# GpSimd takes part of the embedding, a reordered turn of the recurrence, and the last rows of a layer normalised one stage later

## The edit

GpSimd adds the positions, beta and alpha for q = 4 to 7. In a turn, the placing of the next rows is put ahead of the mixing, and the affine step behind the division. In turn 0 ScalarE takes the guess of the inverse before the second projection. The last two q of each layer (the rows handed to the experts) are normalised and stored in the dispatch stage. Dispatch and slot table share one block, twice.

```diff
+        BY_POOL = 4
...
+            def pool_place(q):
+                pool.wait_ge(rows_in[q], 16 * HT)
+                lo = q * HT * D
+                pool.tensor_tensor(h[:, lo:lo + HT * D], h[:, lo:lo + HT * D], pos_sb[:, (q % 2) * HT * D:(q % 2 + 1) * HT * D],
+                                   ALU.add).then_inc(pool_placed, 1)
+
+            def pool_scale(q):
+                pool.wait_ge(z_ready, q + 1)
+                hq = h[:, q * HT * D:(q + 1) * HT * D].rearrange("p (n d) -> p n d", d=D)
+                spread = lambda v: v[:, :].unsqueeze(1).to_broadcast([P, HT, D])
+                pool.tensor_tensor(hq, hq, spread(beta_all), ALU.add).then_inc(pool_beta, 1)
+                pool.wait_ge(pool_beta, q - BY_POOL + 1)
+                pool.tensor_tensor(hq, hq, spread(alpha_all), ALU.mult).then_inc(pool_affine, 1)
+
+            for q in range(BY_POOL, HQ):
+                pool_place(q)
+            for q in range(BY_POOL, HQ):
+                pool_scale(q)
...
@@ the turns on ScalarE
+                if b == 0:
+                    guess_inverse(b, 0)
                 take_projected(b, 1, 1)
-                guess_inverse(b, 0)
+                if b > 0:
+                    guess_inverse(b, 0)
                 take_projected(b, 1, 2)
...
             take_logits("M", B - 1, gated_logits)
-            for q in (HQ - 2, HQ - 1):
-                normalise_router(q)
...
@@ VectorE
             def place(q):
-                dve.wait_ge(rows_in[q], 16 * HT)
...
+                if q >= BY_POOL:
+                    dve.wait_ge(pool_placed, q - BY_POOL + 1)
+                else:
...
             def affine(q):
-                dve.wait_ge(z_ready, q + 1)
...
+                if q >= BY_POOL:
+                    dve.wait_ge(pool_affine, q - BY_POOL + 1)
+                else:
...
+                if b < B - 2:
+                    place(2 * b + 4)
+                    place(2 * b + 5)
                 if b < B - 1:
                     mix_in(b + 1, 0)
                     mix_in(b + 1, 1)
-                if b < B - 2:
-                    place(2 * b + 4)
-                    place(2 * b + 5)
                 recurrence(b, 1)
                 if b < B - 2:
                     scale_y(2 * b + 4)
                     scale_y(2 * b + 5)
                 sums(b, 1)
+                divide(b, 1)
                 if b < B - 2:
                     affine(2 * b + 4)
                     affine(2 * b + 5)
-                divide(b, 1)
-                if b < B - 2:
                     scale_h(2 * b + 4)
                     scale_h(2 * b + 5)
...
+def normalise_last(act, st, rows_stored, ready):
...
+    for q in (2 * B - 2, 2 * B - 1):
+        act.wait_ge(rows_stored[q - 4], 16)
+        for n in range(q * HT, (q + 1) * HT):
+            at = (n % (4 * HT)) * D
+            last = act.activation(xn[:, at:at + D], h[:, n * D:(n + 1) * D], ACT.Identity, scale=rstd[:, n:n + 1], bias=off[:, n:n + 1])
+        last.then_inc(ready, 1)
...
+def store_last(sp, st, rows_dram, rows_stored, ready):
...
@@ dispatch_top2
         def _(sp):
+            store_last(sp, st, rows_dram, rows_stored, last_ready)
             load_experts(sp, st, w1, w2, experts_in)
...
         def _(act):
+            normalise_last(act, st, rows_stored, last_ready)
             act.wait_ge(dif_ready, 1)
...
@@ attention_out
-            for q in range(HQ):
+            for q in range(HQ - 2):
                 sp.wait_ge(xn_ready, q + 1)
...
@@ tower
-            dispatch_top2(nc, st, TILES0, a["L0_ffn_W1"], a["L0_ffn_W2"], experts0_in)
-            slot_table(nc, st, "s0", 2, TILES0)
+            with ExitStack() as ctx:
+                tables = [dispatch_top2(nc, st, ctx, TILES0, xn0, rows0_stored, a["L0_ffn_W1"], a["L0_ffn_W2"], experts0_in),
+                          slot_table(nc, st, ctx, "s0", 2, TILES0)]
+                block = ctx.enter_context(nc.Block())
+                for programs in tables:
+                    programs(block)
...
```

More of the change, by code:

```diff
@@ L119, in front @@
         h_stats, h_mv, h_log, h_rstd, h_off = (small("h_" + x, n) for x, n in (("stats", HT * 6), ("mv", NT * 2), ("log", NT), ("rstd", NT), ("off", NT)))
-        r_stats, r_mv, r_log, r_rstd, r_off = (small("r_" + x, n) for x, n in (("stats", HT * 6), ("mv", NT * 2), ("log", NT), ("rstd", NT), ("off", NT)))
+        r_stats, r_mv, r_log = (small("r_" + x, n) for x, n in (("stats", HT * 6), ("mv", NT * 2), ("log", NT)))
+        r_rstd, r_off = st["rstd"], st["off"]
         y_log = small("y_log", NT)
@@ L159, in front @@
         out_ready, added = sem("fr_out"), sem("fr_added")
+        pool_placed, pool_beta, pool_affine = (sem("fr_pool_" + x) for x in ("placed", "beta", "affine"))
+        BY_POOL = 4
         block = ctx.enter_context(nc.Block())
@@ L246, in _ @@
             pool.wait_ge(ident_made, 2)
+            pool.wait_ge(pos_in, 16)
+            pool.wait_ge(affine_in, 32)
+            def pool_place(q):
[14 more added lines that the diff above has]
+                pool_scale(q)
         ZEROED = 2 * C + 6
@@ L549, in place @@
             def place(q):
-                dve.wait_ge(rows_in[q], 16 * HT)
-                lo = q * HT * D
-                s.step(dve.tensor_tensor(h[:, lo:lo + HT * D], h[:, lo:lo + HT * D], pos_sb[:, (q % 2) * HT * D:(q % 2 + 1) * HT * D], ALU.add))
+                if q >= BY_POOL:
+                    dve.wait_ge(pool_placed, q - BY_POOL + 1)
+                else:
+                    dve.wait_ge(rows_in[q], 16 * HT)
+                    lo = q * HT * D
+                    s.step(dve.tensor_tensor(h[:, lo:lo + HT * D], h[:, lo:lo + HT * D], pos_sb[:, (q % 2) * HT * D:(q % 2 + 1) * HT * D], ALU.add))
                 statistics(q, y_stats, y_mv, y_stat)
@@ L567, in affine @@
             def affine(q):
-                dve.wait_ge(z_ready, q + 1)
[L569 to L572, removed]
+                if q >= BY_POOL:
+                    dve.wait_ge(pool_affine, q - BY_POOL + 1)
+                else:
+                    dve.wait_ge(z_ready, q + 1)
+                    hq = h[:, q * HT * D:(q + 1) * HT * D].rearrange("p (n d) -> p n d", d=D)
+                    spread = lambda v: v[:, :].unsqueeze(1).to_broadcast([P, HT, D])
+                    s.step(dve.tensor_tensor(hq, hq, spread(beta_all), ALU.add))
+                    s.step(dve.tensor_tensor(hq, hq, spread(alpha_all), ALU.mult))
                 statistics(q, h_stats, h_mv, h_stat)
@@ L775, in routing_tables, with slot_table, programs @@
     return t
-def slot_table(nc, st, tag, choices, n_slot_tiles):
+def slot_table(nc, st, ctx, tag, choices, n_slot_tiles):
     pos, number, slot_rows = st["pos"], st["number"], st["slot_rows"]
[L781 to L801, removed]
+    sb, pb, sem = allocators(nc, ctx)
+    W, J, R, F = choices * NT, n_slot_tiles, 16, 4
+    FREE = R // F
+    pos_i = sb(tag + "_pos_i", [P, W], I32)
+    part_i = sb(tag + "_part_i", [P, 2 * W], I32)
+    low = sb(tag + "_low", [P, W], F32)
+    high = sb(tag + "_high", [P, W], F32)
+    at_low = sb(tag + "_at_low", [P, R * P], BF16)
+    at_high = sb(tag + "_at_high", [P, R * J], BF16)
+    places = sb(tag + "_places", [P, R * 2 * J], BF16)
+    empty = sb(tag + "_empty", [P, J], F32)
+    row = sb(tag + "_row", [P, J], F32)
+    row_i = sb(tag + "_row_i", [P, J], I32)
+    ps = pb(tag + "_ps", [P, CHUNK], F32)
+    own = sem(tag + "_own")
+    high_marked = sem(tag + "_high_marked")
+    low_marked = sem(tag + "_low_marked")
+    numbered = sem(tag + "_numbered")
+    placed = sem(tag + "_placed")
+    def programs(block):
         @block.vector
@@ L853, in _ @@
                 last.then_inc(placed, 1)
-def dispatch_top2(nc, st, n_slot_tiles, w1, w2, experts_in):
-    logits, gates, pos = (st[k] for k in ("logits", "gates", "pos"))
[L859 to L878, removed]
+    return programs
@@ new lines, in normalise_last @@
+def normalise_last(act, st, rows_stored, ready):
+    h, xn, rstd, off = (st[x] for x in ("h", "xn_out", "rstd", "off"))
+    HT = TB // 2
+    for q in (2 * B - 2, 2 * B - 1):
[5 more added lines that the diff above has]
+def store_last(sp, st, rows_dram, rows_stored, ready):
+    for q in (2 * B - 2, 2 * B - 1):
+        sp.wait_ge(ready, q - 2 * B + 3)
+        at = (q % 4) * (TB // 2) * D
+        sp.dma_start(rows_dram[q * (S // 2):(q + 1) * (S // 2), 0:D].rearrange("(n p) d -> p n d", p=P),
+                     st["xn_out"][:, at:at + TB // 2 * D].rearrange("p (n d) -> p n d", d=D)).then_inc(rows_stored[q], 16)
@@ new lines, in dispatch_top2, with programs @@
+def dispatch_top2(nc, st, ctx, n_slot_tiles, rows_dram, rows_stored, w1, w2, experts_in):
+    logits, gates, pos = (st[k] for k in ("logits", "gates", "pos"))
+    sb, pb, sem = allocators(nc, ctx)
+    t = routing_tables(sb, "d0", st)
+    rev = st["rev"][:, :]
+    vals2 = sb("d0_vals2", [P, NT * E], F32)[:, :]
+    eq = sb("d0_eq", [P, NT * E], F32)[:, :]
+    oh1 = sb("d0_oh1", [P, NT * E], F32)[:, :]
```

(60 more changed lines are left out.)

## What the kernel has to compute

```python
h = _L0_tok_ref(x, emb, alpha, beta)      # y = emb[x] + pos; alpha * ((y - mean) / sigma + beta)
h = h + _L0_attn_ref(_layernorm(h), ...)  # RWKV: K, V, R projections, a scan over time, output projection
h = h + _L0_ffn_ref(_layernorm(h), ...)   # mixture of 8 experts, top 2 of each token
h = h + _L1_attn_ref(_layernorm(h), ...)  # 16 heads, softmax
h = h + _L1_ffn_ref(_layernorm(h), ...)   # 8 experts, each takes its best 512 tokens
...
def step(carry, kv_t):                    # the scan of _L0_attn_ref
    aa, bb, pp = carry
    kt, vt = kv_t
    ww = U + kt
    p = jnp.maximum(pp, ww)
    e1 = jnp.exp(pp - p)
    e2 = jnp.exp(ww - p)
    y = (e1 * aa + e2 * vt) / (e1 * bb + e2)
    ...
```

## Where the time went without the edit

| | |
|---|---|
| time, median of 3 runs | 1881.72 us (1880.21 to 1885.21) |
| the profiled execution | 1872.91 us, span 1871.3 us |
| front | 0 to 350.9 us |
| dispatch 0 and slot table 0 | 352.6 to about 391 us |
| attention_out ends, dispatch 1 begins | 1632.3, 1633.6 us |
| slot table 1, first gather of the last experts | 1695.0, 1707.3 us |
| 110 to 165 us: VectorE, TensorE, ScalarE, GpSimd busy | 52.3, 47.1, 26.0, 0 us |

### One profiled run, no edit

How to read it: one execution, slowest core, us unless ns; L and a number is a source line. 1 busy time by engine, 2 the same in 40 slices (tenths; PEclk the granted TensorE clock), 3 DMA queues, 4 the chain that set the end, 5 groups by cost and what they waited for, 6 DMA issues and landing times. The chain is left out here.

```text
span 1871.3 us, 29905 instructions
## 1 busy us (share of the span) xinstructions
PE 1569.9 (84%) x8456; PEld 853.0 (46%) x8457; DVE 1265.0 (68%) x2502; ACT 1024.1 (55%) x1516; POOL 378.7 (20%) x643
## 2 busy tenths in 40 slices
PE   2857788269999957988999999999999999615997
PEld 1434445159999944442333233233233321504996
DVE  6798979744444443647888888888788881674221
ACT  4444455254444435654777677677677779403442
POOL 7000000025555530001111111111111110002553
PEclk9978789569999979997999999999999999856999
DMA  5000000522222247560232233233222313593332
GB/s 147 3 1 23 0 23 23 178 96 71 70 70 70 70 123 195 130 136 20 55 60 54 50 60 54 51 58 54 50 54 59 54 51 119 153 259 49 108 104 71
DMA packets 89523, 144.00 MB, mean 77 GB/s; under 512 B 23780, under 2 KB 49124, under 8 KB 89220
## 3 DMA queue, kind: packets, MB, share of 16 engines
q1 hardware_dynamic: 71224, 87.61, 20.9%
q0 software_dynamic: 18160, 54.70, 9.4%
HBM read 87.98 MB, written 48.25 MB: 73 GB/s over the span
## 5 line engine op out<-in xcount | busy, mean ns | idle before, releaser
L1978 DVE TENSOR_REDUCE mx<-at_pr 128x2 f32<-128x512 f32 x960 | 607.9, 686 | 92.2 <-PE at_pr L1866 92.0
L1945 ACT ACTIVATE at_ex<-at_pk 128x1024 f32<-128x1024 f32 x512 | 496.4, 1021 | 187.1 <-PE at_pk L1880 183.3
L1866 PE MATMUL at_pr<-at_k,at_q 96*128 96x512 bf16 x960 | 333.5, 388 | 13.5 <-issue 8.9
L1880 PE MATMUL at_pk<-at_q,at_k 108*128 108x512 bf16 x1024 | 305.5, 381 | 0.9 <-ACT at_ex L1945 0.2
L1890 PE MATMUL at_pv<-at_ex,at_v 128*32 128x512 f32 x2048 | 273.7, 606 | 0.6 <-ACT at_ex L1945 0.6
L1053 PE MATMUL x_ph<-x_xt,x_w_now 128*128 128x128 f32 x1760 | 217.8, 278 | 0.0
L1866 PEld LDWEIGHTS at_pr<-at_k,at_q 96*128 96x128 bf16 x960 | 95.3, 99 | 256.3 <-DVE mx L1978 151.2
L1053 PEld LDWEIGHTS x_ph<-x_xt,x_w_now 128*128 128x128 f32 x1760 | 208.8, 195 | 0.1
L1062 PE MATMUL x_py<-l_w_sb,x_hidt 128*128 x880 | 208.1, 380 | 0.0
L1062 PEld LDWEIGHTS x_py<-l_w_sb,x_hidt 128*128 128x128 f32 x880 | 159.0, 191 | 17.3 <-issue 0.4
L275 PE MATMUL fr_pp<-fr_xt,fr_folded 128*128 128x512 f32 x256 | 119.2, 626 | 46.8 <-ACT fr_kvr L435 46.8
(11 more groups left out here) (312 smaller groups left out, 1850.7 us busy)
## 6 DMA issues: line engine op xcount, KB each, us to landing
l_w_sb<-in_L_ffn_W SPq DMA_DIRECT2D x32, 512.0 KB, 9.7
qk_groups<-qk_parts SPq DMA_DIRECT2D x32, 384.0 KB, 4.6
at_q<-qk_groups SPq DMA_DIRECT2D x96, 128.0 KB, 4.0
at_k<-qk_groups SPq DMA_DIRECT2D x96, 128.0 KB, 6.3
contexts<-at_raw POOLq DMA_DIRECT2D x31, 256.0 KB, 4.3
c_y<-y POOLq DMA_DIRECT2D x14, 512.0 KB, 6.0
at_v<-v_all SPq DMA_DIRECT2D x16, 272.0 KB, 7.5
xn<-xn_out SPq DMA_DIRECT2D x8, 512.0 KB, 2.9
```

Of the source, the lines that this page charges most:

```text
L1866: pe.matmul(ps_r[:, r * CHUNK:(r + 1) * CHUNK], qs[u][0:QROWS, j * S + t * P:j * S + (t + 1) * P], ks[u][0:QROWS, j * S + half * CHUNK:j * ...
L1880: last = pe.matmul(ps_k[:, j * CHUNK:(j + 1) * CHUNK], ks[u][:, j * S + kt * P:j * S + (kt + 1) * P], qs[u][:, j * S + half * CHUNK:j * S ...
L1945: act.activation(ex[:, at:at + 2 * CHUNK], ps_k[:, pair * 2 * CHUNK:(pair + 1) * 2 * CHUNK], ACT.Exp).then_inc(exp_done, 1)
L1978: dve.tensor_reduce(mx[:, to:to + 2], ps_r[:, r * CHUNK:(r + 1) * CHUNK] .rearrange("p (k c) -> p k c", c=KEYS), AX_X, ALU.max).then_inc(m ...
```

## On the chip

Run time went down by 1.2%.

The changed kernel takes 1858.65 us (median of 4 executions, 1853.2 to 1864.14) against 1881.68 us before (1880.21 to 1885.21): a ratio of 0.9875, with a 95% interval of 0.9843 to 0.9907, so 23 us less by the medians. The two profiled executions have spans of 1871.3 and 1851.6 us, 19.7 us apart.

The account below looks back on a forecast made before the run. It took the first stage as bound by a loop of VectorE's half turns and TensorE's and ScalarE's projections. Front 6.5, borders 3.0 and 2.5, dispatch 1 2 us sum to 14, less 1.3: 1869 us, range 1862 to 1877.

Parts of the forecast that it names:

- the statistics behind the division, with a wait for their root, give that back: Turn 0, behind the division on VectorE: statistics and a wait for their root use up the 3.4 us the division gains.
- The forecast for the front: First stage, turns of the recurrence on VectorE, TensorE and ScalarE: about 6.5 us less in all.
- 6.2 and 2.5 us: Front: the recurrence behind turn 0's mixing starts 6.2 us earlier; in turn 1 the additions bring 2.5 us.
- something over 1 us: Turn 1 of the front: this much is lost where ScalarE comes late.
- the mixing waits for the turned rows, so placing ahead of it is free: Turn 0: mixing stays at 88.56, 3.8 us of statistics move ahead of the wait, the following recurrence starts 6.2 us earlier.
- 1.3 us for additions that hold up VectorE: Deduction for twelve GpSimd additions holding VectorE up where both add; most was to fall into 5.4 us of waiting.
- a blocking of 29 us without slack: Way to a slower kernel: GpSimd's twelve additions block VectorE for their whole length, time 1897 us; slower had chance 0.04.
- the 3.4 us that the division was to gain: Turn 0: without the beta and alpha additions the division comes 3.4 us earlier, limited by the inverse, ready at 126.3.
- 3.0 us at the first: Border between front and dispatch 0: 3.0 us of 4.72 us go, mostly spent behind a normalisation of 4.04 us.
- 2.5 us at the slot table: Border ahead of the slot table: the gap of 2.56 us goes, a gain of 2.5 us.
- the second dispatch: Dispatch 1: about 3.4 of 4.93 us go, but experts wait for the 19.86 us store of the gates: 2 us.

## Afterwards

### Why the prediction was wrong

It forecast 1869 us, with 1862 to 1877 as the range, and 1858.65 us was measured. The direction was right; the gain was mis-sized, in the front and around the dispatch stages.

**Main cause of the measured outcome.** In the traces the front of the kernel ended 11.3 us earlier (336.52 against 347.86 us on VectorE), and the borders around the two dispatch stages gave 8 us; together 19.3 of the 19.7 us between the two spans. In the front it was the new order and GpSimd together. With the order alone (all additions on VectorE) the front ended at 346.7 us, 1.2 us earlier than before; with GpSimd alone (the old order) at 353.1 us, 5.2 us later; with both, 11.3 us earlier. A second trace moved the end of the old front to 351.6 us and of the new one to 338.3 us, so the 8 to 10 us between both together and the order alone are larger than this spread of 1.8 to 3.75 us, and the 1.2 us are not.

A turn of the recurrence goes on when the later of two things has happened. One starts at the gated product of the turn before (the end of its division): TensorE and ScalarE then do the output, projections and transposes, and the last turned rows were there 34.3 us later in the kernel before and 32.7 us in the changed one. The other starts where VectorE begins the next recurrence: ScalarE must do its exponentials before it takes TensorE's projections. The order moves the division ahead and shortens the first. The additions on GpSimd shorten what stands between the division and the next recurrence, the second. In the kernel before, the first was the later one: ScalarE had done its exponentials at 143.9 us and idled 5.44 us for TensorE's projection. With the order alone the second was, and TensorE idled 5.94 us for ScalarE. In the changed kernel the two meet: ScalarE takes the projection at 140.9 us, right behind the exponentials, and TensorE, which can go on with it, does so at 142.1 us without idling. ScalarE's line before, and then after:

```profile
149.33 0.60 ACT L435 ACTIVATE fr_kvr<-fr_pp 128x512 f32<-128x512 f32 x1 [5.44 <-PE fr_pp L275]
```

```profile
140.86 0.59 ACT L460 ACTIVATE fr_kvr<-fr_pp 128x512 f32<-128x512 f32 x1
```

In a second trace of the same front ScalarE idled 3.00 us there, so how well they meet changes from one execution to the next.

How much of the time is the front's is less sure than the traces make it. The whole kernel took 1865.48 us with the dispatch part alone (13.5 us less than before, between 9.2 and 18.1), 1861.21 us with the order added to it, 1873.08 us with GpSimd's additions added instead, and 1858.65 us with both. The times show that GpSimd alone costs time, and that the best is both together. They do not settle how much GpSimd adds to the order: 2.6 us by the medians, 6.5 us by the spans.

**Step that failed: "the statistics behind the division, with a wait for their root, give that back".** At the next recurrence they do: in turn 0 the gated product came 7.1 us earlier, the recurrence behind it only 2.9 us. But the time of the front does not follow from that place. The second recurrence of turn 1 came 10.7 us earlier and the gated product of turn 1 11.4 us; from there to the second recurrence of turn 2 both kernels took 41.7 us, so this gain went through whole. The prediction had only the second way by which a turn goes on, and let everything that VectorE does behind the division delay the next turn. With the statistics put back ahead of the division, and nothing else changed, the next recurrence started within 0.9 us of the same place, and the front still ended 14.0 us later, the kernel at 1867.38 us. The forecast for the front was 6.5 us; 11.3 were measured. Its own terms for the front do not make 6.5 either: 6.2 and 2.5 us, less "something over 1 us", are up to 7.7.

**What the prediction did not have: TensorE's clock in the loop.** The stretch behind the gated product begins with 64 small matmuls. Over the traces of all runs they took 10.6 us at a granted clock of 1.00 where TensorE had not idled ahead of them, and 16.5 us at 0.63 after 6.03 and 6.09 us of idling. In between the idle time does not order them: 12.3 us at 0.86 after 1.80 us in the changed kernel, but 15.5 us at 0.67 after 1.06 us in a second trace of the same front; 13.9 us at 0.75 after 3.04 us in the kernel before, but 15.6 us at 0.67 after 1.57 us in its second trace. The levels are 2.4 GHz (1.00) and 1.2 GHz (0.50). So the clock made a difference of up to 5.9 us over these 64, and it is not shown that the earlier gated product itself bought a better one.

**Step that held: the mixing waits for the turned rows, so placing ahead of it is free.** Forecast: the recurrence behind it 6.2 us earlier; measured 6.4 us (93.92 against 100.28). The reason was in part another: with the position additions left on VectorE and the new order it started at 93.80, so the order has all of it and their removal nothing. ScalarE's earlier guess gave part of the room: the gated product ahead of it was ready at 82.9 us instead of 85.5. That edit had no run of its own.

**The cost of sharing.** The prediction took off 1.3 us for additions that hold up VectorE, and had a blocking of 29 us without slack as its way to a slower kernel. The blocking is real and complete: in turn 0 four of VectorE's instructions took 12.4 us instead of 4.4 us, 8.0 us, more than the 7.6 us of the six additions (with their gaps) that left VectorE in that turn, and its busy time rose from 1265.0 to 1270.5 us. This agrees with the Trainium skill, page "SBUF — State Buffer", section "SBUF: two separate sides", where the port pair that VectorE and GpSimd share is an exclusive lock held for the whole instruction. The slack was there, though: VectorE used to be 5.4 us early for the inverse, and now is about 1.3 us late for it. From the second recurrence to its gated product turns 0 and 1 took 32.4 us each, and 30.5 and 31.1 us in the same order with the additions on VectorE. So about 3.3 us of the 16 us came through. Of the 3.4 us that the division was to gain on its recurrence in turn 0, 0.7 us were left (from 29.4 to 28.7 us). The reason why most of it would not hurt was right; the price was 3.3 us, where 1.3 had been taken off.

**The borders.** Forecast 3.0 us at the first, 2.5 us at the slot table; measured 3.4 and 2.3 us, of which 0.4 us were lost again before the experts started. What the prediction did not see is that the two edits lean on each other: with the late normalisation kept and only the two blocks restored, the slot table began 7.9 us later, since SyncE's sixteen loads now stand behind two stores and the border came 0.86 us after the last of them.

**Second step that failed: the second dispatch.** Forecast 2 us, because the store of the gates would stand behind stores and loads that start later. Measured: the border gave 3.9 us (4.93 to 1.00), and the first gather of the last experts came 4.5 us earlier relative to the end of the attention. SyncE had issued its last load at 1662.9 us, 3.7 us before the gates were ready, and their store took 19.27 us instead of 19.86.

**The sum.** Front 6.5 forecast and 11.3 measured, first border and slot table 5.5 and 5.2 (up to the experts' start), second dispatch 2 and 4.5, deduction 1.3 and none beyond the front, and 1.4 us lost again from the start of the first experts to the end of the attention and in the last experts, where the change does nothing: 12.7 forecast, 19.7 measured by the spans. The medians say 23 us. Two profiles of the kernel before differ by 2.8 us in span and by 3.75 us in the front alone, and the unchanged stretch from the first experts to the second dispatch took anything from 1234.8 to 1247.7 us over the traces, so single traces do not carry the last 3 us.

### What to carry to other kernels

Where a loop runs over several engines, list all ways by which one turn releases the next and take the later one at each turn; two edits that each shorten another way can be worth little or less than nothing alone and much together, so a part that failed by itself has not been refuted. The times of such parts need more than one trace each: here two traces of one kernel lay 3.75 us apart in one stage. Wide elementwise work given to GpSimd held up VectorE's wide additions, products and minimum (four additions on GpSimd cost VectorE 8.0 us), though not its statistics: put it where VectorE would wait anyway. An engine that ends a block late, even one that only issues DMAs, holds the border for all, so moving work behind a border should be costed with everything that it pushes back there.

### What the runs showed of the hardware

GpSimd and VectorE alternated, instruction by instruction: each addition on VectorE ended 1.1 us after GpSimd's, and GpSimd's next one 2.2 us after that. GpSimd's addition of 128x1024 was 2.51 us long when it came first, 0.38 us of it beside the end of a scan on VectorE, and 3.2 to 3.3 us when it waited for VectorE's addition; VectorE's took 3.2 us instead of 1.22 us. A VectorE instruction with one input, a minimum with a constant, was held up too (2.72 us instead of 0.69), but not the statistics: while GpSimd added the positions, from 48.0 to 61.5 us, they took 1.41 us as always:

```profile
51.77 3.26 DVE L604 TENSOR_TENSOR h<-h,fr_alpha 128x1024 f32<-128x1024 f32 x1
55.06 1.41 DVE L567 BATCH_NORM_STATS2 fr_h_stats<-h 128x6 f32<-128x256 f32 x4
```

The Trainium skill, page "GPSIMD Engine Reference", section "3.1 Elementwise — side-by-side cycle accounting", has a float32 addition of 2048 elements a partition 1.96 times as long on GpSimd as on VectorE. Here, with 1024 elements, 2.51 against 1.22 us is 2.06 times, and counted from the end of that scan, 2.13 us, it is 1.75 times.

The same kernel's front varied by 3.75 us between two executions, with all its instructions the same; they part where TensorE was granted a clock of 0.75 and 0.67 over the same 64 matmuls. In the second one TensorE had come back to its full clock later, too, in the projection ahead of that: 0.61 against 1.00 from 118 to 122 us, without moving the gated product.
